# A recurrent layer with eight experts: the layer norm of the prefix, the output eviction and the final gating are placed on other engines and at other points

### Which function is being tuned?

```python
def _L0_attn_ref(x, Wr, Wk, Wv, Wo, decay, ln_w):
    B, T, D = x.shape
    r = jax.nn.sigmoid(bitlinear(x, Wr))      # bitlinear: weights quantized to -s, 0, s by row
    k = bitlinear(x, Wk)
    v = bitlinear(x, Wv)
    dec = jax.nn.sigmoid(decay)
    kv = k * v
    positions = jnp.arange(T, dtype=x.dtype)
    log_decay = jnp.log(jnp.clip(dec, 1e-07, None))
    scale = jnp.exp(positions[:, None] * log_decay[None, :])
    scaled = kv / jnp.clip(scale, 1e-10, None)[None]
    cum = jnp.cumsum(scaled, axis=1)
    state = cum * scale[None]
    return bitlinear(rmsnorm(r * state, ln_w), Wo)

def _L0_ffn_ref(x, gate_w, expert_w):
    scores = jnp.einsum('bsh,eh->bse', x, gate_w)
    chosen = jnp.argmax(scores, axis=-1)
    onehot = jax.nn.one_hot(chosen, gate_w.shape[0], dtype=x.dtype)
    expert_out = jnp.einsum('bsh,efh->bsef', x, expert_w)
    return x + jnp.einsum('bsef,bse->bsf', expert_out, onehot)

xn = _layernorm(x, axis=-1)
s = _L0_attn_ref(xn, ...)
g = _silu(_L0_ffn_ref(xn, ...))
x = x + s * g
```

### What was edited?

Four things are altered. In the prefix (prefix=True) the row sums and the normalizing pass of the layer norm are done by VectorE instead of ScalarE. The eviction of the wo product into s_sb is done by ScalarE instead of VectorE, with a copy of its scale column. The final gating is split: the sigmoid and its product stay at hook 4. The two products with s_sb, the addition of x, the store and the load of the next x rows go to hook 5, behind front_B, which is the wk projection of the next stage and the first step of its scan.

```diff
         def emit_ln_math(st, pp, x_hbm, prefix):
-            if True:
+            if prefix:
+                op("vector", lambda e, xs=xs: [
+                    e.reduce_sum(t1c[:, j:j + 1], xs[:, j * D:(j + 1) * D], axis=AX.X)
+                    for j in range(NSUB)],
+                    reads=[f"x{pp}"], writes=["t1c"])
+            else:
                 op("scalar", lambda e, xs=xs: [
                     e.activation(sA[:, j * D:(j + 1) * D], xs[:, j * D:(j + 1) * D],
                                  AF.Identity, accum_out=t1c[:, j:j + 1])
...
-            if True:
+            if prefix:
+                op("vector", lambda e, xs=xs, xnt=xnt: [
+                    e.tensor_scalar(xnt[:, j * D:(j + 1) * D], xs[:, j * D:(j + 1) * D],
+                                    mcol[:, j:j + 1], acol[:, j:j + 1],
+                                    ALU.subtract, ALU.mult)
+                    for j in range(NSUB)],
+                    reads=[f"x{pp}", "mcol", "acol"], writes=[f"xn_tm{pp}"])
+            else:
...
+            op("vector", lambda e: [
+                e.tensor_scalar(rsv2[:, 0:NSUB], rsv[:, 0:NSUB], 1.0, None, ALU.mult)],
+               reads=["rsv"], writes=["rsv2"])
...
-                    op("vector", lambda e, j=j, nh=nh, bank=bank: [
-                        e.tensor_scalar(s_sb[:, j * D + nh * 512: j * D + nh * 512 + 512],
-                                        bank[:, 0:512],
-                                        rsv[:, j:j + 1], None, ALU.mult)],
-                        reads=[bk, "rsv"], writes=["s_sb"])
+                    op("scalar", lambda e, j=j, nh=nh, bank=bank: [
+                        e.activation(s_sb[:, j * D + nh * 512: j * D + nh * 512 + 512],
+                                     bank[:, 0:512], AF.Identity,
+                                     scale=rsv2[:, j:j + 1])],
+                        reads=[bk, "rsv2"], writes=["s_sb"])
...
-        def emit_tail2(st, pp):
+        def emit_tail2a(st, pp):
             op("scalar", lambda e: [
                 e.activation(sD[:, 0:D], stageP[0][:], AF.Sigmoid),
...
                     reads=[f"stageP{j}", "sD"], writes=["sB"])
+
+        def emit_tail2b(st, pp):
+            for j in range(NSUB):
                 op("vector", lambda e, j=j: [
                     e.tensor_tensor(sD[:, j * D:(j + 1) * D], s_sb[:, j * D:(j + 1) * D],
                                     sB[:, j * D:(j + 1) * D], ALU.mult)],
...
             def h4():
                 if st > 0:
-                    emit_tail2(st - 1, pp0)
-                emit_xt_load(st)
+                    emit_tail2a(st - 1, pp0)
 
             def h5():
                 if st + 1 < NST:
                     front_B(st + 1)
+                if st > 0:
+                    emit_tail2b(st - 1, pp0)
+                emit_xt_load(st)
```

More of the change, by code:

```diff
@@ L190, in build_nc @@
         rsv = sb("rsv", [128, 2])
+        rsv2 = sb("rsv2", [128, 2])
         rsl = sb("rsl", [128, 2])
@@ L690, in emit_tail2 @@
                     reads=["s_sb"], writes=["outhbm"], kind="dma")
+        def emit_tail2(st, pp):
+            emit_tail2a(st, pp)
+            emit_tail2b(st, pp)
         quantize_matrix("wk")
```

### What did one profiled run look like?

How to read it: one execution, slowest core, us unless ns; L and a number is a source line. 1 busy time by engine, 2 the same in 40 slices (tenths; PEclk the granted TensorE clock), 3 DMA queues, 4 the chain that set the end, 5 groups by cost and what they waited for, 6 DMA issues and landing times.

```text
span 1292.6 us, 17502 instructions; the slowest of 8 cores (1272.2 to 1292.6 us)
## 1 busy us (share of the span) xinstructions
PE 922.3 (71%) x5760; PEld 555.7 (43%) x5760; DVE 727.0 (56%) x1453; ACT 431.7 (33%) x881; POOL 94.9 (7%) x236
## 2 busy tenths in 40 slices
PE   0221256666665487997998798998889789799883
PEld 0111145454444363653553454454455355365331
DVE  4777755555555635346646454564564544655554
ACT  3444464444442435213414403502601701431101
POOL 0000001111111100000000000000000000000000
PEclk9999997777766688999999999999899899899997
DMA  3333436889877875454664664574574483563560
GB/s 100 102 111 114 121 120 134 201 200 199 200 163 181 206 244 187 154 182 159 233 230 137 222 208 169 180 265 146 179 250 155 163 289 131 195 253 138 195 261 33
DMA packets 39978, 229.81 MB, mean 178 GB/s; under 512 B 6096, under 2 KB 8144, under 8 KB 30672
## 3 DMA queue, kind: packets, MB, share of 16 engines
q0 software_dynamic: 19584, 167.78, 41.6%
q1 hardware_dynamic: 20304, 60.91, 15.2%
HBM read 220.28 MB, written 25.17 MB: 190 GB/s over the span
## 4 chain that ended last, share of the span: by engine, by line
PE 48%; DVE 29%; DMA 7%; issue 7%; ACT 7%; DVEq 1%; SPq 0%; ACTq 0%; POOL 0%; POOLq 0%
PE pb L488 21%; PE pb L592 20%; PE pb L643 4%; DVE qwb L270 4%; DMA ebuf<-escr 3%; DMA out<-s_sb 3%; DVE xn_fm L401 3%; DVE sC L266 3%; PE pb L276 2%; DVE wkT L291 2%; DVE moe L608 2%; DVE sC L542 2%; DVE wvT L291 2%; DVE sD L526 2%; DVE sD L536 1%
## 5 line engine op out<-in xcount | busy, mean ns | idle before, releaser
L592 PE MATMUL pb<-ebuf,xn_fm 128*128 128x512 bf16 x2048 | 478.9, 396 | 65.2 <-DVE moe L608 34.3
L592 PEld LDWEIGHTS pb<-ebuf,xn_fm 128*128 128x128 bf16 x2048 | 205.2, 101 | 329.6 <-issue 114.6
L608 DVE SCALAR_TENSOR_TENSOR moe<-pb,ohb,moe 128x512 bf16<-128x512 f32 x224 | 167.8, 749 | 77.9 <-PE pb L592 64.2
L276 PE MATMUL pb<-identb,qwb 128*128 128x128 bf16 x384 | 48.6, 307 | 213.8 <-DVE qwb L270 213.8
L488 PE MATMUL pb<-xn_fm,wkT 128*128 128x256 bf16 x1024 | 134.3, 300 | 8.4 <-DVE xn_fm L401 8.4
L276 PEld LDWEIGHTS pb<-identb,qwb 128*128 128x128 bf16 x384 | 37.2, 138 | 225.0 <-issue 225.0
L488 PEld LDWEIGHTS pb<-xn_fm,wkT 128*128 128x128 bf16 x1024 | 109.7, 108 | 33.1 <-issue 10.3
L488 PE MATMUL pb<-xn_fm,wvT 128*128 128x256 bf16 x1024 | 116.0, 275 | 2.7 <-DVE sC L510 2.7
L488 PEld LDWEIGHTS pb<-xn_fm,wvT 128*128 128x128 bf16 x1024 | 100.9, 99 | 16.9 <-issue 3.0
L570 POOL DMA_DIRECT2D ebuf<-escr x64 | 33.8, 528 | 754.1 <-PE pb L592 672.4
L548 ACT COPY carryb<-sC 128x1 f32<-128x1 f32 x64 | 6.7, 187 | 241.5 <-DVE sC L542 241.5
(11 more groups left out here) (98 smaller groups left out, 878.7 us busy)
## 6 DMA issues: line engine op xcount, KB each, us to landing
ebuf<-escr POOLq DMA_DIRECT2D x64, 2048.0 KB, 9.8
ebuf<-ewt POOLq DMA_DIRECT2D x64, 256.0 KB, 15.8
escr<-ebuf POOLq DMA_DIRECT2D x8, 2048.0 KB, 7.2
stageQ<-wk SPq DMA_DIRECT2D x16, 512.0 KB, 3.3
stageQ<-wv SPq DMA_DIRECT2D x16, 512.0 KB, 3.3
xb<-xpre SPq DMA_DIRECT2D x16, 512.0 KB, 11.3
xb<-xmain SPq DMA_DIRECT2D x16, 512.0 KB, 10.8
stageQ<-xmain SPq DMA_DIRECT2D x16, 512.0 KB, 8.2
```

The source lines that it names most:

```text
L276: return [e.matmul(bank[:, i2 * 128:(i2 + 1) * 128], qwbf[:, (4 * q + i2) * 128:(4 * q + i2 + 1) * 128], ident[:], start=True, stop=True) ...
L592: ins.append(e.matmul(bank[:, 0:512], xnf[:, kc * ST + j * 128: kc * ST + (j + 1) * 128], kbuf[:, kc * D + nh * 512: kc * D + nh * 512 + 512],
L608: e.scalar_tensor_tensor(dst, bank[:, 0:512], ohcol, src2, ALU.mult, ALU.add)],
```

### How long did it take before?

| | |
|---|---|
| time, median of two | 1294.5 us (1291.77 and 1297.24) |
| the profiled execution: time, span of its slowest core | 1294.1 us, 1292.6 us |
| span of the other cores | 1272.2 to 1285.4 us |
| TensorE (PE) matmul | 922.3 us, 71% |
| VectorE (DVE) | 727.0 us, 56% |
| ScalarE (ACT) | 431.7 us, 33% |
| GpSimd (POOL) | 94.9 us, 7% |
| PE busy in 600 to 800 us | 179.67 of 200 us |
| expert load ebuf<-escr, 2048 KB, issue to landing, median | 9.8 us |
| store out<-s_sb, 512 KB, issue to landing, shortest, median, longest | 2.6, 5.9, 10.1 us |

### What did the forecast say?

TensorE was taken to bound the main stages, with VectorE stalling it now and then. The sum 1.5 - 14 - 2 = -14.5 us turned 1294.5 into 1280 us, range 1264 to 1295.

### What happened to the run time?

The kernel now needs 0.91% less time.

| | before | after |
|---|---|---|
| time, median of the runs side by side | 1300.18 us (28 runs) | 1277.43 us (29 runs) |
| span of the eight cores in the profiled execution | 1272.2 to 1292.6 us | 1266.3 to 1276.0 us |
| PE, DVE, ACT busy, on the slowest core | 922.3, 727.0, 431.7 us | 910.5, 733.8, 417.4 us |

The ratio is 0.9909, with a 95% interval of 0.9884 to 0.9934. It leaves out every run that lies more than 1.5% above the fastest of its own kernel, which keeps 26 of the 29 runs after but only the 11 shortest of the 28 before, as the kernel before scatters widely by itself (most of its runs lie between 1279.5 and about 1307 us), so the ratio of the medians above, 1277.43/1300.18 = 0.983, lies lower.

What follows compares the result with a forecast made beforehand.

Steps and rivals of the forecast that it cites:

- The main cause: Main stages: second half's final add waits for first half's store, stalling TensorE; moving the store gains 14 of 16.9 us.
- The prefix, in the stages after the first: Two reductions and two passes, at most 4.9 us, with ScalarE's part about fill VectorE's 8.17 us idle before the scan.
- The first normalization: Start of the prefix: the only normalization with nothing over it, so plus 1.5 us, once.
- The end: Very end of the kernel: the 2.35 us gate addition no longer queues behind the s_sb eviction, minus 2 us.
- The rival: Main stages: store keeps taking 10 us in its new place; waits in six stages add 24 us, about 1304 us.

### Why was the prediction right, and where its sizes were off?

The prediction said 1280 us from 1294.5, a ratio of 0.989, and the ratio came out as 0.9909, the time as 1277.43 us. The direction and the main cause were right. That the numbers agree so well is partly luck. The sum took off 14.5 us, and between the medians of all runs the kernel lost 22.8 us; but it started from the median of two runs, 5.7 us below the 1300.18 us of 28 runs, so a gain 8.3 us too small ended only 2.6 us too high. And the ratio of 0.9909 counts only the 11 shortest of the 28 runs before. Three sizes of the sum were off, and one term, a loss at the end, was not in it.

**The main cause, as forecast.** The prediction put the gain down to one wait of VectorE, and that is what the kernel gained by. In the kernel before, VectorE sometimes stalled in the final gating: the addition of the second half waits for the store of the first half out of the same buffer, up to 7.9 us on the slowest core and 8.0 us on another. The expert sums queue behind it, TensorE waits for them up to 5.2 us, and then runs its next 32 matmuls in up to 8.75 us instead of 7.07. Two ways of removing the consequence gave the same time: with the gating moved behind the next wk projection alone the kernel took 1281.2 us, and with nothing moved but the two halves of s_sb tracked apart it took 1281.3 us, against 1302.8 us beside them. In both, no core waited at that expert any more. With the halves tracked apart the store is issued where it was before, so it is the wait, and not the moment of the store, that cost the time. The other candidate, that VectorE was held by the eviction of the wo product, is out: with that eviction alone moved to ScalarE the median stayed at 1299.0 us. The order of VectorE's work fits what the Trainium skill says in "PSUM — Partial Sum Buffer", section "Engine vs sequencer instructions", that the queues of ScalarE, VectorE and GpSimd are strict FIFO: the expert sums, whose data were ready, stood behind one addition that was not.

**The size of that term: 14 us forecast, 21.6 us measured with the split alone.** This term was sized too small. The prediction took the stalls of one profiled execution, 16.9 us on its slowest core, and discounted them, as if the execution were typical. It took 1294.1 us, while the median of all runs was 1300.2 us. The stall is not in every stage or on every core: in the profiled execution TensorE waited over 0.9 us for it five times in 56, four of them on one core. The time is that of the slowest of eight cores, so it is set by whichever core is struck most in that run. In ten of the eleven runs of the kernel before that were made beside the split (all but the longest), the median core took 1276.0 us and the slowest 1300.7 us; with the split it was 1274.6 and 1279.7 us. The change hardly moved the typical core, by 1.4 us; it cut the distance of the slowest one from it from 24.7 to 5.1 us. That the unprofiled runs' longer cores have the same wait in them is inferred, from its going when the wait is taken away; no trace shows one of those executions.

**The prefix, in the stages after the first: as forecast.** The four VectorE passes (two reductions and two normalizing passes of a stage's layer norm) were said to fill the idle time of VectorE before the first scan step, not to pass it. In the first three prefix stages of each kernel's slowest core that idle time was 4.87, 7.12 and 8.33 us before and is 1.96, 0.81 and 1.86 us now: VectorE still waits for the projection there, and not TensorE for VectorE. The reduction was priced at 1.23 us and took 1.17 us (2.33 us for two); the normalizing pass takes 0.77 us.

**The first normalization: plus 1.5 us forecast, plus 3.6 us measured at its own place, and nothing at the end.** Two lines of the timeline of the kernel after, on its slowest core, show the delay:

```profile
170.84 2.33 DVE L334 TENSOR_REDUCE t1c<-xb 128x1 f32<-128x1024 f32 x2
...
177.55 1.54 DVE L373 TENSOR_SCALAR xn_tm<-xb,mcol,acol 128x1024 bf16<-128x1024 f32 x2 [1.07 <-ACT acol L368]
179.00 2.19 DVE L512 TENSOR_SCALAR sA<-iot,nLc 128x256 f32<-128x256 f32 x8
...
184.33 9.86 PE L501 MATMUL pb<-xn_fm,wkT 128*128 128x256 bf16 x64 [1.01 <-DVE xn_fm L414]
```

The row sums can't begin before the last weight casts have left VectorE, where ScalarE had begun them at 166.66 us. And the scan's first operands (L512) now follow the normalizing pass on the same engine, where they had run beside it, so the transposed tiles are evicted later. What the sum left out is the repayment. The prefix stages with the layer norm on VectorE gain a little: as means of the cores, from the first to the last prefix projection the whole change takes 230.4 and 230.7 us in its two executions, and the five kernels with that layer norm wholly on ScalarE take 231.6 to 232.2 us (the kernel before 231.9 us). The larger part is the clock of the first two main projections, which took 8.4 and 7.15 us on every core, against 9.9 and 8.7 us with the start put back. The later start was granted 2.4 GHz after less of the first one and kept it through a wait of 2.74 us; with the start put back the clock had fallen again in that wait, and the first 3 us of the second projection ran at 1.2 GHz (granted clock 0.50) on all eight cores. At the first expert the kernel with the whole change stands where the kernel before stood, at 482.3 us, and the whole change took 1277.5 us against 1278.5 us on the same chip with the first normalization put back, which is the same within the scatter. The Trainium skill, "TensorE: Matmul & The Clock Gate", section "What's actually happening", says that the chip looks at TensorE's activity in a free-running rhythm that no kernel sets, so that the moment of the rise depends on where in it the matmuls begin. By that rule the gain would not be bound to come again on each execution; the two executions here agree on 16 of 16 cores, while of 48 cores with the earlier start, from six executions, 36 had the slow projection and 12 the fast one.

**The end: minus 2 us forecast, minus 2.4 us measured for that step, minus 1.0 us in all.** The prediction said that the gate addition (expert sum plus normalized input) no longer queues behind the last eviction. With the eviction put back on VectorE the kernel (without the layer norm part) took 1281.2 us, and 1278.7 us with it on ScalarE; from the last matmul to the end of the span, as a mean of the eight cores, these were 19.0 and 16.6 us. But the kernel before took 17.6 us there: the split by itself makes the end 1.3 us longer, and the prediction had no term for that. Both products of the sigmoid now come before the first half's addition and store, and the last addition waits 1.48 us for that store, where it had waited 0.36 us on the slowest core before. The 21.6 us of the split hold this loss already. The timeline of the kernel after, at the end:

```profile
1253.26 2.36 DVE L674 TENSOR_TENSOR stageP<-moe,xn_tm 128x1024 f32<-128x1024 bf16 x2
1254.30 0.69 ACT L667 ACTIVATE s_sb<-pb,rsv 128x512 f32<-128x512 f32 x1 [1.25 <-PE pb L659]
...
1259.42 0.69 ACT L667 ACTIVATE s_sb<-pb,rsv 128x512 f32<-128x512 f32 x1 [1.04 <-PE pb L659]
1260.13 1.28 ACT L687 ACT_TABLE_LOAD   x1
1261.42 1.06 ACT L687 ACTIVATE sD<-stageP 128x1024 f32<-128x1024 f32 x1
...
1263.53 2.56 DVE L692 TENSOR_TENSOR sB<-stageP,sD 128x1024 f32<-128x1024 f32 x2 [7.90 <-ACT sD L688]
...
1271.55 1.23 DVE L703 TENSOR_TENSOR s_sb<-stageQ,sD 128x1024 f32<-128x1024 f32 x1 [1.48 <-DMA out<-s_sb]
```

The gate addition (L674) runs under the first wo matmuls, where it had followed the last eviction. The sigmoid's table load, 1.28 us, stands in the way in both kernels: it followed the gate addition before and follows the last eviction now. One ScalarE eviction takes 0.69 us where VectorE took 0.75 us. The Trainium skill, "ScalarE: Activation LUTs", section "What ACT_TABLE_LOAD costs", gives about 280 ns plus 0.833 ns per element for an ACTIVATE with one pointer operand, an estimate of 0.71 us for 512 elements; the trace agrees with 0.69 us.

**The rival: the store keeps costing 10 us in its new place and VectorE becomes the limit, 1304 us.** It did not come. On the slowest core the store that VectorE waits for, the first half's, landed in 2.7 to 4.4 us in the six stages that have a stage before and one after them, and held VectorE 3.6 us at most; the second half's took 10.0 to 11.8 us and held nothing. The expert behind the wv projection waited on no core. (By the rival's own terms, 2.5 + 4.9 + 7.7 against 14.1 us, its first wait would have been 1.0 us and not 1.5.) The wait before the last expert of a stage stayed between 1.8 and 2.2 us. Only the last main stage, which has no projections of a next stage to cover the store, still shows the old chain, on the same core:

```profile
1232.37 1.23 DVE L703 TENSOR_TENSOR s_sb<-stageQ,sD 128x1024 f32<-128x1024 f32 x1 [8.33 <-DMA out<-s_sb]
1233.51 3.31 DVE L621 SCALAR_TENSOR_TENSOR moe<-pb,ohb,moe 128x512 bf16<-128x512 f32 x4
1234.40 15.65 PE L605 MATMUL pb<-ebuf,xn_fm 128*128 128x512 bf16 x64 [5.74 <-DVE moe L621]
```

That holds for all eight cores: in the last stage this addition waits 6.9 to 8.4 us for the store now, where it had waited 4.0 to 5.7 us before. With the two halves tracked apart it does not wait there either.

**Left open.** Why a store of 512 KB lands in 2.6 us one time and in 10.1 us another was not tried; in the stage around 729 us of the profiled execution before, where it took 9.9 us, a new expert load of 2 MB was issued 0.7 us behind it, but in all six stages of that core one was issued 0.6 to 1.2 us behind the store, and the store took 4.2 to 10.1 us. Why the earlier start loses the clock in the wait between two projections on most cores and not on all was not tried either. The whole change together with the two halves tracked apart was not run, so what the wait in the last stage still costs is not known. The difference of the medians (1300.2 to 1277.4 us, 22.8 us) compares with 21.6 us for the split, 2.5 us for the eviction and about nothing for the layer norm, 24.1 us; the two agree within the scatter of the runs.

### What carries over to other kernels?

When the time is that of the slowest of several cores, look at all cores' spans, and at several runs, before sizing a stall: a wait that strikes one core in eight decides the time, and one trace can show too little of it. Where an in-order engine waits for a transfer out of a buffer, ask what stands behind that wait; either track the parts of the buffer apart or put the work where the next engine has enough queued, and both give the same. Look at the last stage by itself: what is hidden in every other stage may have nothing to hide behind there. A delay ahead of a long, nearly idle stretch of TensorE need not reach the end, since it can shift where the clock rises and falls.

### What was not expected of the hardware?

A start that came 3.6 us later, as a mean of the cores, was wholly repaid 270 to 300 us further on. Against the kernel with only the first normalization put back, two projections gave 3.1 us of it, at another mean granted clock (0.93 instead of 0.79 over the stretch with the same 128 matmuls). And the kernel before ran its median core within 1.4 us of the kernel with the split, while its slowest core stood 24.7 us above that median, another core from run to run.
